# Attention block: every tile enters ahead of the first pair and leaves in the last seven pairs

**Profile.** The page is one execution under the profiler, slowest core; times in us unless marked ns, Lnnn a source line. Parts: engine busy times, 40 slices in busy tenths (PEclk is TensorE's granted clock), DMA queues, the critical chain, the costliest instruction groups (busy, mean ns, idle before and its releaser), DMA issues. The chain is left out here.

```text
span 1380.4 us, 25388 instructions
## 1 busy us (share of the span) xinstructions
PE 940.6 (68%) x8625; PEld 670.8 (49%) x8626; DVE 795.2 (58%) x1389; ACT 570.5 (41%) x1028; POOL 523.1 (38%) x495
## 2 busy tenths in 40 slices
PE   7966557278799997257777767677664005999990
PEld 6853333245456665134555545455543003777770
DVE  6959686757544555334976666775852641333335
ACT  2551100535333334065655556566532332444430
POOL 0132247454012221245656556556433282222221
PEclk9985579579899999666968879888766556999995
DMA  8405000326452221200500000000000461121214
GB/s 223 144 6 133 11 1 4 119 82 230 158 149 59 59 56 44 67 31 1 136 7 2 1 1 1 2 2 1 1 1 1 166 233 56 52 55 52 55 41 160
DMA packets 61659, 89.87 MB, mean 65 GB/s; under 512 B 19054, under 2 KB 53330, under 8 KB 59146
## 3 DMA queue, kind: packets, MB, share of 16 engines
q1 hardware_dynamic: 53712, 73.11, 17.9%
q0 software_dynamic: 7584, 15.62, 3.2%
q10 hardware_dynamic: 281, 0.04, 0.0%
HBM read 60.65 MB, written 27.69 MB: 64 GB/s over the span
## 5 line engine op out<-in xcount | busy, mean ns | idle before, releaser
L937 POOL DMA_INDIRECT sums<-f_ys,f_xb x86 | 82.3, 957 | 350.7 <-DVE f_ys L1109 330.7
L1099 DVE TENSOR_TENSOR f_gl<-f_pt,f_gh 128x512 f16<-128x512 f32 (+1 forms) x104 | 82.8, 796 | 119.4 <-ACT f_gh L987 119.4
L1163 PE MATMUL f_py<-f_w,f_gh 128*128 (+1 forms) x1004 | 118.6, 247 | 6.7 <-DVE h L1104 4.7
L931 POOL DMA_INDIRECT slots<-f_xr,f_pos x72 | 78.7, 1093 | 62.6 <-DVEq L1071 41.3
L1093 DVE SCALAR_TENSOR_TENSOR f_g<-f_ph,f_act 128x512 f32<-128x512 f32 x61 | 42.1, 689 | 100.2 <-ACT f_act L976 100.2
L1698 POOL TENSOR_TENSOR at_qsl<-at_qs,at_qsh 128x864 f16<-128x864 f32 x32 | 58.3, 1821 | 96.1 <-ACT at_qsh L1531 66.0
L1163 PEld LDWEIGHTS f_py<-f_w,f_gh 128*128 128x128 f16 x1004 | 88.1, 98 | 10.0 <-DVE f_gl L1099 4.9
L976 ACT ACTIVATE f_act<-f_ph 128x512 f32<-128x512 f32 x61 | 36.4, 597 | 130.7 <-PE f_ph L87 130.3
L1620 DVE SCALAR_TENSOR_TENSOR at_vl<-at_pv,at_vh 72x768 f16<-72x768 f32 x32 | 30.1, 939 | 100.7 <-ACT at_vh L1536 100.7
L1174 PE MATMUL f_pt<-ident,f_g 128*128 128x128 f32 x502 | 72.1, 273 | 12.2 <-DVE f_gl L1099 12.2
L1702 POOL TENSOR_TENSOR at_sm<-at_sm,at_rs 72x864 f32<-72x864 f32 x32 | 54.6, 1708 | 63.6 <-DVE at_rs L1627 63.6
(11 more groups left out here) (401 smaller groups left out, 2966.1 us busy)
## 6 DMA issues: line engine op xcount, KB each, us to landing
room<-in_f_w SPq DMA_DIRECT2D x9, 1408.0 KB, 7.2
room<-in_f_w SPq DMA_DIRECT2D x8, 1344.0 KB, 7.1
pp_x<-in_x SPq DMA_DIRECT2D x18, 480.0 KB, 3.5
f_xb<-slots SPq DMA_DIRECT2D x86, 96.0 KB, 1.9
slots<-fill SPq DMA_DIRECT2D x10, 679.0 KB, 11.1
pp_wl<-in_tok_w SPq DMA_DIRECT2D x5, 720.0 KB, 14.6
at_zin<-sums SPq DMA_DIRECT2D x6, 576.0 KB, 4.0
f_xr<-sums SPq DMA_DIRECT2D x3, 1152.0 KB, 8.3
```

Source lines behind the costliest of these rows:

```text
L931: nc.gpsimd.indirect_dma_start(out=slots, out_offset=bass.IndirectOffsetOnAxis(ap=pos[:, a, t:t + 1], axis=0), in_=xr[:, a, t, :], in_offs ...
L937: nc.gpsimd.indirect_dma_start(out=sums, out_offset=bass.IndirectOffsetOnAxis(ap=xb[u][:, ROW + DB - 1:ROW + DB].bitcast(I32), axis=0), in ...
L1099: TT(gl[:, u % 2], pt[:].rearrange("p (m q) -> p m q", m=nm), gh[:, u % 2], ALU.subtract).then_inc(gl_done, 1)
L1163: ins = nc.tensor.matmul(py[:, 0:D], a[:, v, k, :], w[:, e, o + k * D:o + (k + 1) * D], start=(j == 0 and k == 0), stop=(j == 2 and k == n ...
```

**Timings so far.**

- time, median of 2: 1381.28 us
- profiled execution: 1382.2 us, span 1380.4 us
- TensorE: 940.6 us, 68%
- VectorE: 795.2 us, 58%
- ScalarE: 570.5 us, 41%
- GpSimd: 523.1 us, 38%
- mean granted TensorE clock: 0.81
- attention stage, first VectorE work to last write of `xx`: 574.4 to 1067.3 us

**Task.**

```python
h = _L0_tok_ref(x, ...)                                       # [64, 36, 192]
h = _layernorm(h + _L0_attn_ref(h, ...), axis=-1)             # dynamic convolution
h = _layernorm(h + _L0_ffn_ref(h, ...), axis=-1)              # 8 experts, top 2, and a shared one
h = _layernorm(h + _L1_attn_ref(h, ...), axis=-1)             # the attention block
h = _layernorm(h + _L1_ffn_ref(h, ...), axis=-1)              # 8 experts, top 2

def _L1_attn_ref(x, w_qkv, w_out, b_out, scale):              # 12 heads of 64
    qkv = x @ w_qkv.T
    q, k, v = jnp.split(qkv, 3, axis=-1)
    q, k, v = (t.reshape(b, n, h, dh).transpose(0, 2, 1, 3) for t in (q, k, v))
    q = q * jax.lax.rsqrt(jnp.linalg.norm(q, axis=1, keepdims=True) + EPS)
    k = k * jax.lax.rsqrt(jnp.linalg.norm(k, axis=1, keepdims=True) + EPS)
    dots = jnp.einsum('bhid,bhjd->bhij', q, k)
    scores = jax.nn.softmax(dots / scale[:, None, None], axis=-1)
    out = jnp.einsum('bhij,bhjd->bhid', scores, v)
    out = out.transpose(0, 2, 1, 3).reshape(b, n, h * dh)
    return out @ w_out.T + b_out
```

**Modification.** All six groups enter ahead of the first pair, and all 18 tiles leave in the turns from 25 to 32, two or three in one turn, at three places of the engines' orders. The mixed outputs `oh` and `ol` hold all 2304 rows instead of 1152, the projection of a leaving tile goes to the bank of `pq`, whose query and key projections are over by then, instead of `po`, and entering and leaving tiles share `gsh` and `gsl`. The adding of the expert sums to the first six tiles moves from attention to the end of the expert block, behind its last scatter. The attention weights are split in five pieces, one in each of five blocks. The order of GpSimd's `gains` and `split_out` is exchanged, and turning out is last in TensorE's order.

```diff
+ADDED = 2
...
+    parts = [slice(c * NT // 3, (c + 1) * NT // 3) for c in range(3)] if regroup is None else [slice(0, 3 * ADDED)]
...
-            else:
-                for c in range(3):
-                    part = slice(c * NT // 3, (c + 1) * NT // 3)
-                    sp.dma_start(z[:, part], sums[0:2 * T, :].rearrange("(t p a) c -> p t a c", p=P, a=2)[:, part]).then_inc(sums_in[c], 16)
+            for c, part in enumerate(parts):
+                sp.dma_start(z[:, part], sums[0:2 * T, :].rearrange("(t p a) c -> p t a c", p=P, a=2)[:, part]).then_inc(sums_in[c], 16)
...
-                if later is not None and type(n) is int and n == NB - 5:
-                    later["scalar"](act, spare)
+                if later is not None and type(n) is int and NB - 7 <= n < NB - 2:
+                    later["scalar"](act, spare, n - NB + 7)
...
-            for c in range(3 if regroup is None else 0):
+            for c, part in enumerate(parts):
                 dve.wait_ge(sums_in[c], 16)
-                part = slice(c * NT // 3, (c + 1) * NT // 3)
-
-                ch.link(nc.vector.scalar_tensor_tensor(h[:, part, :], h[:, part, :], 2.0, z[:, part, 0, :], ALU.mult, ALU.add))
+                if c == 0 and regroup is not None:
+                    dve.wait_ge(h_back, 16)
+                ch.link(nc.vector.scalar_tensor_tensor(h[:, part, :], h[:, part, :], 2.0 if regroup is None else 1.0, z[:, part, 0, :], ALU.mult, ALU.add))
                 ch.link(TT(h[:, part, :], h[:, part, :], z[:, part, 1, :], ALU.add))
...
-        def hi(act, spare):
+        half = 3 * INNER // 2
+
+        def pieces(spare):
...
+            cut = lambda x, k: x[:, k * half:(k + 1) * half]
+            return ([(cut(a, k), cut(self.wqh, k), cut(self.wql, k), slice(0, P)) for k in range(2)]
+                    + [(cut(b, k), cut(self.wqb, k), cut(self.wqb, k), slice(DB, P)) for k in range(2)] + [(o, self.woh, self.wol, slice(0, P))])
+
+        def hi(act, spare, k):
+            src, to, _, _ = pieces(spare)[k]
             act.wait_ge(w_in, 32)
-            nc.scalar.activation(self.wqh, a, ACT.Copy, scale=WS)
-            nc.scalar.activation(self.wqb, b, ACT.Copy, scale=WS)
-            nc.scalar.activation(self.woh, o, ACT.Copy, scale=WS).then_inc(w_hi, 1)
...
+            nc.scalar.activation(to, src, ACT.Copy, scale=WS).then_inc(w_hi, 1)
...
+        def lo(dve, spare, k):
+            if k == 0:
...
+            src, hi_part, to, at = pieces(spare)[k]
+            dve.wait_ge(w_hi, k + 1)
+            nc.vector.scalar_tensor_tensor(to[at], src[at], WS, hi_part[at], ALU.mult, ALU.subtract)
...
-        oh, ol = sb("oh", [P, NM, RT * P], F16), sb("ol", [P, NM, RT * P], F16)
+        oh, ol = sb("oh", [P, NM, T], F16), sb("ol", [P, NM, T], F16)
...
-        zin = [sb(f"zin{u}", [P, TG, 2, D]) for u in range(2)]
+        zin = [o[:, NM - 1].bitcast(F32).rearrange("p (t a c) -> p t a c", t=TG, a=2) for o in (oh, ol)]
...
-        gsh, gsl = sb("gsh", [P, TG, 2 * P], F16), sb("gsl", [P, TG, 2 * P], F16)
-        esh, esl = sb("esh", [P, 2, 2 * P], F16), sb("esl", [P, 2, 2 * P], F16)
+        gsh, gsl = sb("gsh", [P, 2 * TG, 2 * P], F16), sb("gsl", [P, 2 * TG, 2 * P], F16)
...
+        pp = pq[:, 0:D]
...
-        ENTER = (-15, -12, -8, 1, 5, 9)
-        LEAVE = [-(-P * (t + 1) // PAIR) for t in range(NT)]
+        ENTER = (-12, -10, -8, -7, -6, -5)
+        LEAVE = (25, 25, 26, 26, 27, 27, 28, 28, 29, 29, 30, 30, 30, 31, 31, 31, 32, 32)
         LAST = LEAVE[-1] + 4
-        turns = sorted([(ENTER[t // TG] + 3 + t % TG, 0, t) for t in range(NT)] + [(LEAVE[t] + 3, 1, t) for t in range(NT)])
-        turn_no = {(kind, t): n for n, (_, kind, t) in enumerate(turns)}
-        EARLY = 3 * TG
-        early = (po[:], pt[:, 1], pss[:, 1], pv[:, 1])
+        SLOTS = 3
+        assert all(P * (t + 1) <= PAIR * LEAVE[t] for t in range(NT))
+        place_of = lambda t: t - LEAVE.index(LEAVE[t])
+        early = (po[:], pt[:, 1], pv[:, 1])
...
-            for k in range(NT // TG):
-                if k >= 2:
-                    sp.wait_ge(z_used, k - 1)
-                sp.dma_start(zin[k % 2][:], z[:, group(k)]).then_inc(z_in[k % 2], 16)
+            for k in range(ADDED, NT // TG):
+                if k >= ADDED + 2:
+                    sp.wait_ge(z_used, k - 1 - ADDED)
+                sp.dma_start(zin[k % 2], z[:, group(k)]).then_inc(z_in[k % 2], 16)
...
-                if n >= LEAVE[0]:
-                    pe.wait_ge(p_out, sum(i <= n for i in LEAVE))
...
+            def turn_in(k):
+                pe.wait_ge(g_lo, k + 1)
+                for t in range(k * TG, (k + 1) * TG):
+                    if t >= len(early):
+                        pe.wait_ge(x_out, t - len(early) + 1)
+                    turn_rows(t)
 
             def turn_out(t):
                 pe.wait_ge(e_lo, t + 1)
-                turn_rows(t, turn_no[1, t], esh[:, t % 2], esl[:, t % 2])
+                pe.wait_ge(x_out, NT + t)
+                pe.wait_ge(v_lo, min(LEAVE[t] + 3 + 1, PAIRS - 1) + 2)
+                turn_rows(NT + t)
...
             def project(t):
-                last = LEAVE[t] - 1
+                last = -(-P * (t + 1) // PAIR) - 1
                 pe.wait_ge(o_hi, last + 1)
                 pe.wait_ge(o_lo, last + 2)
+                pe.wait_ge(pq_out, PAIRS // GP * USES + 1)
                 pe.wait_ge(p_out, t)
-                at = slice(t % RT * P, (t % RT + 1) * P)
+                at = slice(t * P, (t + 1) * P)
                 for k, (a, b) in enumerate(((oh, woh), (ol, woh), (oh, wol))):
                     for m in range(NM):
-                        ins = nc.tensor.matmul(po[:, 0:D], a[:, m, at], b[:, m * D:(m + 1) * D], start=(k == m == 0), stop=(k == 2 and m == NM - 1))
+                        ins = nc.tensor.matmul(pp, a[:, m, at], b[:, m * D:(m + 1) * D], start=(k == m == 0), stop=(k == 2 and m == NM - 1))
                 ins.then_inc(p_done, 1)
 
-            every(ahead(0), of_pair(2, scores), entering_tile(turn_in), leaving(3, turn_out), ahead(1), leaving(0, project), values(0),
-                  ahead(2), values(1), ahead(3), of_pair(1, turn), ahead(4), of_pair(0, mix))
+            every(entering(3, turn_in), ahead(0), of_pair(2, scores), leaving(0, project, 0), ahead(1), values(0), ahead(2), values(1),
+                  leaving(0, project, 1), ahead(3), of_pair(1, turn), ahead(4), of_pair(0, mix), leaving(0, project, 2), leaving(3, turn_out))
...
-                before = n - RT * P // PAIR
-                if before >= 0:
-                    act.wait_ge(p_done, tiles_of((before + 1) * PAIR))
-                at = slice(n * PAIR % (RT * P), n * PAIR % (RT * P) + PAIR)
+                at = slice(n * PAIR, (n + 1) * PAIR)
...
-            every(ahead(0), entering_tile(unload), leaving(3, lambda t: unload(t, turn_no[1, t])), ahead(1), of_pair(7, roots),
-                  of_pair(3, scaled_hi), ahead(2), of_pair(1, values_hi), ahead(3), of_pair(2, exponentials), of_pair(1, turned_hi),
-                  ahead(4), of_pair(0, mixed_hi), entering(2, split_in), leaving(1, first_norm), leaving(2, split_out))
+            every(entering(3, unload_group), ahead(0), ahead(1), of_pair(7, roots), of_pair(3, scaled_hi), ahead(2), of_pair(1, values_hi),
+                  ahead(3), of_pair(2, exponentials), of_pair(1, turned_hi), ahead(4), of_pair(0, mixed_hi), entering(2, split_in),
+                  leaving(3, lambda t: unload(NT + t)), leaving(1, first_norm), leaving(2, split_out))
...
             def add_in(k):
-                dve.wait_ge(z_in[k % 2], 16 * (k // 2 + 1))
                 a = group(k)
-                in_ch.link(nc.vector.tensor_tensor(h[:, a, :], h[:, a, :], zin[k % 2][:, :, 0, :], ALU.add))
-                ins = nc.vector.tensor_tensor(h[:, a, :], h[:, a, :], zin[k % 2][:, :, 1, :], ALU.add)
-                ins.then_inc(z_used, 1)
-                dve.wait_ge(z_used, k + 1)
+                if k >= ADDED:
+                    dve.wait_ge(z_in[k % 2], 16 * ((k - ADDED) // 2 + 1))
+                    in_ch.link(nc.vector.tensor_tensor(h[:, a, :], h[:, a, :], zin[k % 2][:, :, 0, :], ALU.add))
+                    nc.vector.tensor_tensor(h[:, a, :], h[:, a, :], zin[k % 2][:, :, 1, :], ALU.add).then_inc(z_used, 1)
+                    dve.wait_ge(z_used, k - ADDED + 1)
...
-            every(of_pair(3, scale), of_pair(2, centre), of_pair(7, roots), of_pair(1, values_lo), leaving(0, add_out), of_pair(2, total),
-                  of_pair(1, turned_lo), of_pair(0, mixed_lo), entering(0, add_in), entering(1, norm_in), leaving(1, norm_out))
+            every(entering(0, add_in), entering(1, norm_in), of_pair(3, scale), of_pair(2, centre), leaving(0, add_out, 0), of_pair(7, roots),
+                  of_pair(1, values_lo), of_pair(2, total), leaving(0, add_out, 1), of_pair(1, turned_lo), of_pair(0, mixed_lo),
+                  leaving(0, add_out, 2), leaving(1, norm_out))
...
```

(91 more changed lines are left out.)

5 lines of the change are left out of this document (removed).

**After the run.** Faster: a run takes 6.3% less time than it did.

The changed kernel takes 1294.78 us (median of 2 runs, 1293.82 to 1295.74), 86.5 us less than before; the ratio is 0.937, with a 95% interval from 0.929 to 0.946. The forecast was 1338 us, 1318 to 1358 us: the direction was right and the size was half of what came.

The account below looks back on a forecast made before the run. Attention was taken to be bound by the distance from pair to pair, not by any engine's busy time. Terms 74 + 6 - 9 - 3 - 7 - 18 gave 43 us less: 1338 us, range 1318 to 1358 us.

Parts of the forecast that it names:

- weights in pieces: End of the expert block: splitting the attention weights in pieces mostly removes TensorE's idle 7.98 us, 6 us back.
- moved sums: Between expert block and attention: the sums wait for the last scatter and a load of their own, 3 us net cost.
- entering, to pair 0: Ahead of the first pair: three more groups enter, partly overlapped by the first projections, 9 us more instead of 19.
- pair 0 to pair 25: Attention with all tiles moved out: 24 intervals, each 3.1 us shorter, give 74 us back.
- pair 25 to pair 31: Last pairs of attention, where tiles now leave: distance grows from 11.8 to 13 us, 7 us more.
- behind pair 31, to the end of attention: After the last pairs: ten tiles still to leave instead of three, 18 us more.
- the pairs are bound by the distance: Attention: the distance from one pair to the next, not any engine's busy time, sets the time; 13.1 us before.
- Pairs without tiles 10 us apart: Pairs 1 to 25: with no tile between them, about 10 us apart instead of 13.1, from 9.8 over pairs 1 to 3.
- two tiles in a turn: Last pairs: each interval has two tiles instead of about one, a projection some 3.3 us each, so 13 us a pair.
- a tile behind pair 31 costs 2.5 us: End of attention: estimated cost of each tile still to leave after the last pairs, 2.5 us.
- TensorE's clock: Rival in attention: it or GpSimd's chain holds undisturbed pairs at 11.5 us or more; about 1383 us, no separate chance given.

**Why the prediction was wrong: the size was half, since the larger of two causes was not priced.**

**The main cause of the gain is the order in which the engines take a leaving tile's steps, 44 us; the late leaving adds 30 us.** Four kernels with the same entering, sums and weights show them:

| | turning out ahead of the values | turning out last |
|---|---|---|
| tiles leave as soon as they can | 1369.32 us | 1323.84 us |
| tiles leave in the last seven pairs | 1338.42 us | 1294.78 us |

The new order is worth 45.5 us with early leaving and 43.6 with late; the late leaving is worth 30.9 us in the old order and 29.1 in the new one. The two add up. (The changed kernel was timed on its own, beside 1381.28 us for the kernel before, the other three beside 1384.15; by the ratios the differences to it are 40 us in the lower row and 25 us in the right column.) What is left to the kernel before, 15 us, is entering, sums and weights together.

**The step that failed is the exchange of the order: it was named in the change, and no term of the sum priced it. It measured 43.6 us.** With the late leaving and the old order the kernel took 1338.42 us, the very figure of the forecast. By stretches, against the kernel before (us, from the traces):

| stretch | forecast | late leaving, old order | changed kernel |
|---|---|---|---|
| weights in pieces | -6 | -10.9 | -10.7 |
| moved sums | +3 | -1.8 | -1.8 |
| entering, to pair 0 | +9 | +17.9 | +17.9 |
| pair 0 to pair 25 | -74 | -89.9 | -89.9 |
| pair 25 to pair 31 | +7 | -0.8 | -11.3 |
| behind pair 31, to the end of attention | +18 | +43.7 | +10.5 |
| elsewhere | 0 | -0.2 | -3.0 |
| sum | -43 | -41.9 | -88.3 |

So the missing 43 us of the forecast are the order's, 10.6 between pairs 25 and 31 and 33.2 behind pair 31. That all the rest comes to -42 us, 1 us from the forecast's sum, is luck: its terms are off by 5 to 26 us each, and their errors cancel.

**That the pairs are bound by the distance and not by busy time held.** VectorE's busy time in the whole span is 795.2 us before and 801.6 after, and the time falls by 86.5.

**Pairs without tiles 10 us apart: the mechanism held, the size was off.** The forecast took 9.8 us, read over pairs 1 to 3, and rounded it up for the long reciprocal. But of those two intervals, 9.16 and 10.42 us, one had the reciprocal already, where in a group of four it is one in four. (3 x 9.16 + 10.42) / 4 is 9.5 us, and the kernel after shows 9.4 us over 24 intervals. This term came to 89.9 us in the two traces where 74 was forecast. With early leaving the new order alone takes pairs 0 to 25 from 309.0 to 285.0 us; with late leaving no tile is left in them and the order changes nothing there (238.4 us with the old one, 238.5 with the new).

**That two tiles in a turn make the last pairs longer, 13 us a pair, was wrong in either order.** They are 9.9 us apart, and 11.6 with the old order, where 11.8 us before was to grow to 13. The count was off too: before, 18 tiles leave over 32 turns, about one in two turns and not one in each, and with late leaving the first tile is projected only 13.6 us into these 59.3. The forecast priced a tile by the work that it adds, and took no account of where in a turn that work is asked for. What a tile cost before was a loop through four engines. TensorE turned a tile out at the head of its turn and waited there for GpSimd's split; the split waited for ScalarE's copy of the tile, which stood behind a step that waited for VectorE's normalising, and for gains that waited for it too; and that normalising was the last step of VectorE's turn, behind the mixing of the pair. So no engine could run ahead into the next turn. This wait of TensorE was 46.9 us over 18 tiles in the kernel before. With early leaving it was 47.3 us in the old order and 6.6 us with turning out last; with late leaving it was 47.0 us in the old order and 12.6 us in the changed kernel. With late leaving and the old order TensorE still stood 5.29 us ahead of a turning out, the last pairs took 69.9 us and the rest 81.6, against 59.3 and 48.4. With GpSimd's part of the exchange alone undone, no difference can be told (1299.05 us against 1294.78); with TensorE's and ScalarE's part alone undone, the kernel took 27.4 us more.

The Trainium skill, page "PSUM — Partial Sum Buffer", section "Engine vs sequencer instructions", says that the queues of ScalarE, VectorE and GpSimd are strictly first in, first out, and that matmuls start in program order. The trace agrees: with late leaving and the old order, ScalarE's copy of a tile whose gains were done a turn earlier started at 942.86 us, right behind the step of another tile for which ScalarE had waited 2.41 us.

**That a tile behind pair 31 costs 2.5 us and that this end grows by 18 us** held only for the new order, which the sum did not consider. There the end grows from 30.4 us with early leaving to 48.4 with late, 18.0 us for seven tiles; in the old order from 38.7 to 81.6, 42.9 us. Against the kernel before the changed one is 10.5 us longer here.

**Three more groups ahead of the first pair for 9 us was too little.** It took 17.9 us more from the first statistics to pair 0. The forecast had 19 us by the distance of two groups and took 10 off for overlap with the first projections, for which no row stood. The same groups leave pairs 0 to 16, which take 192.4 us instead of 213.3 with the leaving as before, so that entering ahead is worth only 3 us on balance.

**The moved sums for 3 us: wrong by sign.** They gave 1.8 us. VectorE waits 8.61 us for their load at the end of the expert block, but before it had waited 3.52 us for a load at the head of attention and added there, and the statistics now begin attention.

**The weights in pieces for 6 us** were priced too low: 10.7 us in the traces, of which 6.3 are from the spread over five blocks; put back in one turn they cost 6.5 us by the medians, 3.6 by the ratios.

**TensorE's clock** was left out of the sum. The granted clock between pairs 1 and 25 was 0.83 before and 0.91 after, and TensorE's busy time there fell from 229.92 to 187.95 us, partly since tiles went and partly by the clock. The Trainium skill, page "TensorE: Matmul & The Clock Gate", section "What's actually happening", says that the clock is held down by default and that activity releases it. The rows agree in direction: behind pair 31, with late leaving, TensorE waits 40.8 us for the split in the old order at a granted clock of 0.67, and 12.6 us in the new one at 0.81. The same matmuls there (396 and 395) take it 40.23 us and 30.86, so by these rows some 9 of the 33.2 us that the order gives back in this stretch can have come by way of the clock, as an estimate. What the clock gave by itself no run separates.

What stays open: the late leaving also takes the projection out of the PSUM bank that the mixing uses, and spreads projecting and adding over three places of the turn. TensorE's wait on that bank was 20.2 us with early leaving in the new order, and it isn't there with late leaving. How much of the 29 us comes from the bank or the places and how much from the tiles' work being elsewhere is not shown: the places were not tried, and with early leaving the bank of `pq` could not be, since it is not free while projections are made ahead.

**What to carry to other kernels.**

In a loop where every engine has a fixed order, price a moved step by where its result is made in the producer's order and where it is asked for in the consumer's. A step that is asked for at the head of a turn and made at the end of the turn before joins both engines into one chain; asking for it at the end of the turn took no work away and was worth more here (44 us) than moving the work to the last turns (30 us). Price each thing that a change does, the order too, and do not take a sum that comes near for a proof of its terms. When a distance is read for a forecast, take it over a whole period of the loop: two intervals of a group of four gave 9.8 us, the whole period 9.5, and the pairs came out at 9.4.

**What was not expected of the hardware.**

Nothing in the operations that were compared. The projection of a third of a tile took 1.12 us before, at a granted clock of 0.50 (the 1.2 GHz level). After, it took the same 1.12 us at 0.50, and 0.66 us at 1.00 (the 2.4 GHz level), as in this timeline of TensorE:

```profile
892.12 1.12 PE L1486 MATMUL at_pq<-room,at_oh 128*128 128x192 f16 x6 [2.81 <-DVE h L1658]
...
898.41 0.66 PE L1486 MATMUL at_pq<-room,at_ol 128*128 128x192 f16 x6
```

The first of these stands behind 2.81 us of idle time. The forecast took the lower level for all of them.
